# A GRU over eight cores: two products with a blended weight in place of three, in part of the warm-up

**Profile.** The page is one execution under the profiler, slowest core; times in us unless marked ns, Lnnn a source line. Parts: engine busy times, 40 slices in busy tenths (PEclk is TensorE's granted clock), DMA queues, the critical chain, the costliest instruction groups (busy, mean ns, idle before and its releaser), DMA issues.

```text
span 239.3 us, 13579 instructions; the slowest of 8 cores (235.4 to 239.3 us)
## 1 busy us (share of the span) xinstructions
PE 219.6 (92%) x6092; PEld 207.1 (87%) x6092; DVE 183.8 (77%) x418; ACT 155.6 (65%) x385; POOL 32.4 (14%) x47
## 2 busy tenths in 40 slices
PE   2399999999799998999999999999999999899994
PEld 1278787999788997899899999999999999899993
DVE  1376699589787886889777786897869877888886
ACT  3366887387868777785867556666548656476741
POOL 0000000022222231242200000000013320232210
PEclk9999999999999999999999999999999999999999
DMA  6999999000000000000000000000000000200010
GB/s 111 234 307 336 326 328 315 9 3 3 5 0 5 3 7 3 4 5 3 5 3 5 7 3 3 5 3 5 7 3 7 3 5 3 95 3 5 3 73 22
DMA packets 5531, 13.61 MB, mean 57 GB/s; under 512 B 608, under 2 KB 3808, under 8 KB 4704
## 3 DMA queue, kind: packets, MB, share of 16 engines
q1 hardware_dynamic: 5184, 12.70, 17.1%
q10 hardware_dynamic: 288, 0.01, 0.1%
HBM read 11.66 MB, written 1.05 MB: 53 GB/s over the span
## 4 chain that ended last, share of the span: by engine, by line
PE 77%; DVE 9%; ACT 5%; issue 4%; DMA 3%; SPq 0%; DVEq 0%; ACTq 0%
PE own_bank L935 36%; PE past_bank L935 25%; PE spare L1042 4%; PE spare L1045 4%; PE spare L1048 4%; PE spare L935 3%; DMA x_own<-x_own_in 3%; DVE h_hi L688 2%; DVE taken L682 2%; ACT cand L417 1%; ACT past_hi L473 1%; DVE peaks L650 1%; ACT w_store L406 1%; DVE w_store L600 0%; DVE hist L692 0%
## 5 line engine op out<-in xcount | busy, mean ns | idle before, releaser
L935 PE MATMUL own_bank<-h_hi,w_store 128*128 128x65 f16 x1392 | 51.5, 193 | 4.0 <-DVE h_hi L719 2.4
L935 PEld LDWEIGHTS own_bank<-h_hi,w_store 128*128 128x128 f16 x1392 | 46.3, 97 | 5.6 <-issue 5.2
L935 PE MATMUL past_bank<-past_hi,w_store 128*128 128x64 f16 (+1 forms) x1248 | 49.1, 194 | 0.7 <-issue 0.4
L935 PEld LDWEIGHTS past_bank<-past_hi,w_store 128*128 128x128 f16 x1248 | 42.2, 98 | 1.1 <-issue 1.0
L935 PE MATMUL past_bank<-past_h,w_store 128*128 128x64 f16 x912 | 35.6, 194 | 0.6 <-issue 0.2
L460 ACT ACTIVATE own_bank<-x_sums 128x260 f32<-128x260 f32 x84 | 32.3, 391 | 4.4 <-DVE x_sums L611 2.4
L935 PEld LDWEIGHTS past_bank<-past_h,w_store 128*128 128x128 f16 x912 | 30.6, 98 | 1.4 <-issue 0.8
L935 PE MATMUL own_bank<-rh_hi,w_store 128*128 128x65 f16 x688 | 25.5, 193 | 1.4 <-DVE rh_hi L666 1.2
L935 PEld LDWEIGHTS own_bank<-rh_hi,w_store 128*128 128x128 f16 x688 | 23.0, 97 | 2.0 <-issue 1.8
L682 DVE SCALAR_TENSOR_TENSOR taken<-cand,z_gate 128x260 f32<-128x260 f32 x28 | 12.0, 430 | 15.6 <-ACT cand L417 15.3
L417 ACT ACTIVATE cand<-own_bank 128x260 f32<-128x260 f32 x28 | 10.7, 384 | 19.5 <-PE own_bank L935 19.5
(11 more groups left out here) (100 smaller groups left out, 367.2 us busy)
## 6 DMA issues: line engine op xcount, KB each, us to landing
ring<-w_in SPq DMA_DIRECT2D x6, 1024.0 KB, 13.6
ring<-x_past_in SPq DMA_DIRECT2D x4, 780.0 KB, 10.5
ring<-w_in SPq DMA_DIRECT2D x4, 256.0 KB, 8.3
x_own<-x_own_in SPq DMA_DIRECT2D x2, 272.0 KB, 7.3
x_own<-x_own_in SPq DMA_DIRECT2D x1, 544.0 KB, 8.3
out<-y SPq DMA_DIRECT2D x1, 512.0 KB, 3.6
out<-y SPq DMA_DIRECT2D x1, 384.0 KB, 3.8
out<-y SPq DMA_DIRECT2D x1, 128.0 KB, 1.7
```

What stands on the lines that cost most here:

```text
L935: return nc.tensor.matmul(dst, weights, v, start=False, stop=True, skip_group_check=True)
```

**Timings so far.**

- time, median of 3: 240.21 us (239.52 to 242.58)
- the profiled execution's own time: 241.17 us
- its span (slowest of 8 cores): 239.3 us (the cores 235.4 to 239.3)
- granted TensorE clock: 0.996 to 1.0 on every core
- TensorE busy, matmuls: 219.6 us (92%) x6092
- VectorE busy: 183.8 us (77%) x418
- ScalarE busy: 155.6 us (65%) x385
- chain that ended last, by engine: PE 77%, DVE 9%, ACT 5%, issue 4%, DMA 3%

**Task.**

```python
# B = 2 sequences, T = 2048 steps, 512 features, 512 hidden; CHUNK_SIZE = 4
do_prop = ((t + 1) % CHUNK_SIZE == 0) & (t < T - 1)
def step(h, inp):
    x_t, prop = inp
    comb = concatenate([x_t, h])
    z = sigmoid(comb @ Wz + bz)
    r = sigmoid(comb @ Wr + br)
    h_cand = tanh(concatenate([x_t, r * h]) @ Wh + bh)
    h_new = (1.0 - z) * h + z * h_cand
    h_next = where(prop, tanh(h_new @ Wp + bp), h_new)   # the "pass"
    return (h_next, h_new)
_, ys = scan(step, h0, (xs, do_prop))
out = x + ys
```

**Patch.** At steps 14, 15 and 16, and in the passes after steps 12 and 16, own uses two products: the high weight times the high state, and a blended weight (high + 65 x low, fp16) times a low state that is formed as 65/64 of the state minus its high part. The seeds of these steps are scaled by 65/64 and the activations' scale undoes it. On TensorE the blended products are separate groups, and past's groups are placed anew around them. VectorE makes the blended weights of four blocks in eight half-block instructions: two in the start-up section, two behind step 4, one each behind steps 1, 2, 3 and 8; they are kept in memory that is not in use at that time. Seven of the fourteen weight maxima stay on VectorE, at steps 12 and 13 and from 20 on; the other seven become sums of squares on ScalarE, behind steps 18, 19, 21, 22, 23, 25 and 26. Maxima of the inputs and weights at steps 1 to 4 and 14 to 16 are gone from there.

```diff
-FULL_FROM, PASS_FULL_FROM = 14, 12
...
+LOW_FROM, PASS_LOW_FROM = 14, 12
+THREE_FROM, PASS_THREE_FROM = 17, 20
...
+POOL_KEEPS_TO = LOW_FROM
+BLEND_SHIFT = 2.0 ** 6
+BLEND = 1.0 + 1.0 / BLEND_SHIFT
...
+BLEND_ORDER = [P_BLOCK, H_BLOCK + R, H_BLOCK + Z, H_BLOCK + C]
...
-PEAK_STEPS = [1, 2, 3, 4, PASS_FULL_FROM] + list(range(PASS_FULL_FROM + 1, LAST))
-PAST_PEAKS = [17, 18, 19, 21]
...
+BLENDS_AT = {1: [(H_BLOCK + R, 0)], 2: [(H_BLOCK + R, 1)], 3: [(H_BLOCK + Z, 0)], 4: [(H_BLOCK + Z, 1), (H_BLOCK + C, 0)], 8: [(H_BLOCK + C, 1)]}
+W_PEAK_STEPS = [12, 13, 20, 22, 23, 24, 27]
+X_PEAK_STEPS = [25, 26]
+PAST_PEAK_STEPS = [17, 18, 19, 21]
+SQUARE_STEPS = [18, 19, 21, 22, 23, 25, 26]
+W_PEAKS, SQUARES = len(W_PEAK_STEPS), len(SQUARE_STEPS)
...
-TALLIES = 3
+TALLIES, FLAGS = 3, 5
...
+        w_blend = {P_BLOCK: y_blends[:, 0], H_BLOCK + R: y_blends[:, 1], H_BLOCK + Z: ring_blends[:, 0], H_BLOCK + C: ring_blends[:, 1]}
+        squared = ring[:, 1, 0:BLOCK // 2].rearrange("p (k n) -> p k n", k=HALF)
         y_part = sb("y_part", [P, KT, CHUNKS])
 
         peaks, ranges = sb("peaks", [P, PEAKS]), sb("ranges", [P, RANGES])
...
+        def blends(n):
+
+            return LOW_FROM <= n < THREE_FROM
+
+        def pass_blends(n):
+
+            return PASS_LOW_FROM <= n < PASS_THREE_FROM
+
...
                 act.wait_ge(own_summed[g], n)
-                nc.scalar.activation(dst[:], own_sums[g], func, scale=1.0 / SUM_SCALE).then_inc(own_done[g], 1)
...
-                nc.scalar.activation(dst, bias_seed[:, PR].unsqueeze(2).to_broadcast(list(dst.shape)), ACT.Copy).then_inc(p_seeded[j], 1)
+                blended = j == 0 and pass_blends(q * PROP)
+                nc.scalar.activation(dst, bias_seed[:, PR].unsqueeze(2).to_broadcast(list(dst.shape)), ACT.Copy, scale=scale_of(blended)).then_inc(p_seeded[j], 1)
...
-                nc.scalar.activation(own_sums[g], x_sums[:, g, phase, :, first:first + OWN], ACT.Copy).then_inc(seeded[g], 1)
+                nc.scalar.activation(own_sums[g], x_sums[:, g, phase, :, first:first + OWN], ACT.Copy, scale=scale_of(blends(n))).then_inc(seeded[g], 1)
...
+            def square(i):
+
+                b, half = divmod(W_PEAKS + i, 2)
+                act.wait_ge(w_lo_ready, lows_to(H_BLOCK + C))
+                act.wait_ge(square_ready, i) if i else None
+                nc.scalar.activation(squared, w_hi[:, b, half * HALF:(half + 1) * HALF], ACT.Square, accum_out=squares[:, i:i + 1]).then_inc(square_ready, 1)
...
                         seed_pass(1, j)
                 if n in PAST_SPLIT_AT:
                     split_past(PAST_SPLIT_AT[n])
+                if n in SQUARE_STEPS:
+                    square(SQUARE_STEPS.index(n))
             past_gate(C, past_cand, ACT.Tanh, LAST)
...
+            def blend_w(b, half):
+
+                dve.wait_ge(w_lo_ready, lows_to(b) - 1 + half)
+                some = slice(half * HALF, (half + 1) * HALF)
+                nc.vector.scalar_tensor_tensor(w_blend[b][:, some], w_lo[:, b, some], BLEND_SHIFT + 1.0, w_hi[:, b, some], ALU.mult, ALU.add).then_inc(w_blend_ready, 1)
...
+            def peak(i, src, axes):
                 nc.vector.tensor_reduce(peaks[:, i:i + 1], src, axes, ALU.max, apply_absolute_value=True).then_inc(peak_ready, 1)
...
+            def low_part(low, whole, high, blended):
+
+                if blended:
+                    return nc.vector.scalar_tensor_tensor(low[:], whole[:], BLEND, high[:], ALU.mult, ALU.subtract)
+                return nc.vector.tensor_tensor(low[:], whole[:], high[:], ALU.subtract)
...
+                if n >= LOW_FROM:
                     nc.vector.tensor_tensor(rh[:], r_gate[:], h[:], ALU.mult).then_inc(rh_ready, 1)
                     dve.wait_ge(rh_hi_ready, n)
-                    dve.wait_ge(rh_ready, n - FULL_FROM + 1)
-                    nc.vector.tensor_tensor(rh_lo[:], rh[:], rh_hi[:], ALU.subtract).then_inc(rh_lo_ready, 1)
+                    dve.wait_ge(rh_ready, n - LOW_FROM + 1)
+                    low_part(rh_lo, rh, rh_hi, blends(n)).then_inc(rh_lo_ready, 1)
...
                     dve.wait_ge(h_hi_ready, made + 1)
-                    nc.vector.tensor_tensor(h_lo[:], new[:], h_hi[:], ALU.subtract).then_inc(h_lo_ready, 1)
...
             split_w(P_BLOCK, 0)
             first_state()
             split_w(P_BLOCK, 1)
+            blend_w(P_BLOCK, 0)
             keep(13)
             split_w(H_BLOCK + R, 0)
             split_w(H_BLOCK + R, 1)
+            blend_w(P_BLOCK, 1)
             past_first_state()
             past_seed_next(0, Z)
...
+                    x_peak(X_PEAK_STEPS.index(n))
+                elif n in PAST_PEAK_STEPS:
+                    past_peak(PAST_PEAK_STEPS.index(n))
                 if n == LAST - 1:
                     check_ranges()
 
             past_new_state(LAST)
             dve.wait_ge(lows_counted, 1)
-            dve.wait_ge(low_flags_ready, 3)
-            nc.vector.tensor_scalar(ranges[:, PEAKS:RANGES], low_counts, 0.5, None, ALU.is_ge).then_inc(ranges_checked, 1)
+            dve.wait_ge(low_flags_ready, FLAGS)
...
+            def part_product(dst, weights, v):
+
+                for m in range(KT):
+                    for k in range(KT):
+                        last = product(dst[:, m, :], weights[:, k, m * P:(m + 1) * P], v[:, k, :])
+                return last
...
                 pe.wait_ge(h_hi_ready, states_before(n))
-                own_product(own_sums[g], H_BLOCK + g, h_hi, h_lo, n >= FULL_FROM, h_lo_ready, lows_before(n)).then_inc(own_summed[g], 1)
+                if blends(n):
+                    part_product(own_sums[g], w_hi[:, H_BLOCK + g], h_hi)
+                    return
+                own_product(own_sums[g], H_BLOCK + g, h_hi, h_lo, n >= LOW_FROM, h_lo_ready, lows_before(n)).then_inc(own_summed[g], 1)
+
+            def own_gate_blend(n, g):
+
+                if blends(n):
+                    if n == LOW_FROM:
+                        pe.wait_ge(w_blend_ready, blends_to(H_BLOCK + g))
+                    pe.wait_ge(h_lo_ready, lows_before(n))
+                    part_product(own_sums[g], w_blend[H_BLOCK + g], h_lo).then_inc(own_summed[g], 1)
...
+            def own_candidate_blend(n):
+
+                if blends(n):
+                    if n == LOW_FROM:
+                        pe.wait_ge(w_blend_ready, blends_to(H_BLOCK + C))
+                    pe.wait_ge(rh_lo_ready, n - LOW_FROM + 1)
+                    part_product(own_sums[C], w_blend[H_BLOCK + C], rh_lo).then_inc(own_summed[C], 1)
...
                     pe.wait_ge(w_lo_ready, lows_to(P_BLOCK))
                 pe.wait_ge(h_hi_ready, states_before(n) + 1)
-                own_product(p_sums(n // PROP, 0), P_BLOCK, h_hi, h_lo, n >= PASS_FULL_FROM, h_lo_ready, lows_after(n)).then_inc(own_summed[PR], 1)
...
+                    part_product(p_sums(n // PROP, 0), w_hi[:, P_BLOCK], h_hi)
+                    return
+                own_product(p_sums(n // PROP, 0), P_BLOCK, h_hi, h_lo, n >= PASS_LOW_FROM, h_lo_ready, lows_after(n)).then_inc(own_summed[PR], 1)
+
+            def own_pass_blend(n):
+
+                if pass_blends(n):
+                    if n == PASS_LOW_FROM:
+                        pe.wait_ge(w_blend_ready, blends_to(P_BLOCK))
+                    pe.wait_ge(h_lo_ready, lows_after(n))
+                    part_product(p_sums(n // PROP, 0), w_blend[P_BLOCK], h_lo).then_inc(own_summed[PR], 1)
...
                 if after_prop(n):
                     if n > 1:
                         own_pass(n - 1)
+                        if pass_blends(n - 1):
+                            fill(n, R)
+                        own_pass_blend(n - 1)
                         past_candidate(n - 1)
-                    fill(n, R)
+                    if not pass_blends(n - 1):
+                        fill(n, R)
                     fill(n, Z)
                     own_gate(n, R)
                     own_gate(n, Z)
+                    own_gate_blend(n, R)
+                    own_gate_blend(n, Z)
                     if n > 1:
                         past_pass(n - 1)
                     for u in UNITS_AT.get(n, ()):
                         x_unit(u)
                     own_candidate(n)
+                    own_candidate_blend(n)
                     fill(n, C)
                 else:
                     own_gate(n, R)
-                    past_candidate(n - 1)
-                    own_gate(n, Z)
+                    if blends(n):
+                        own_gate(n, Z)
+                        own_gate_blend(n, R)
+                        past_candidate(n - 1)
+                        own_gate_blend(n, Z)
+                    else:
+                        past_candidate(n - 1)
+                        own_gate(n, Z)
                     fill(n, R)
                     for u in UNITS_AT.get(n, ()):
                         x_unit(u)
                     own_candidate(n)
                     fill(n, Z)
+                    own_candidate_blend(n)
```

(97 more changed lines are left out.)

9 lines of the change are left out of this document (6 added, 3 removed).

**Predicted.** The prediction took TensorE's order to set the time in the steps that change, with groups 0.48 us apart. From 240.2 us it took 3.9 us of gain and added 3.6 us of loss: 239.9 us, range 237.2 to 242.4 us.

**After the run.** Change in run time: +0.57%.

The changed kernel took 241.97 us (median of 42 runs) and the kernel before 240.18 us (42 runs); the ratio of the two is 1.0057, with a 95% interval of 1.0041 to 1.0074. It is slower by 0.57%, or 1.4 us. (In some executions part of the cores had a lower clock; the ratios leave these out, the medians do not.) The profiled execution took 242.23 us.

The account below looks back on a forecast made before the run.

Parts of the forecast that it names:

- the sum of the gains: Steps 14 to 16 give back 3.5 us and the later pass about 0.4 us: 3.9 us in all.
- the sums of squares on ScalarE: About 1.1 us each on ScalarE, expected to fit the slack of steps with 13 to 15 groups.
- Eleven groups of 16 matmuls go: Three groups in each of steps 14 to 16, one in each of two passes: 5.3 us of TensorE's work, partly returned.
- Each shortened step waits 0.25 us: Steps 14 to 16: three past groups (1.45 us) cover a 1.73 us chain, about 0.25 us new waiting each.
- The pass after step 12 gains nothing, the one after step 16 gains 0.4 us: The earlier pass is bound by the chain and a maximum that stays; only the later gives about 0.4 us.
- The two blends in the start-up cost 1.65 us: Start-up: past state comes 2.4 us later less about 0.75 us of slack, so TensorE waits 1.65 us.
- Behind step 4 a second blend costs 1.2 us: Behind step 4 TensorE already waits for the state behind the maximum; a second piece adds 1.2 us.
- Behind step 8 a blend costs 0.75 us: Behind step 8 the new blend on VectorE was expected to cost 0.75 us.
- The strongest way to slower: Seven squares each delay the following reset gate 0.6 us, 4.2 us; with larger waits about 245.5 us; slower by over 2%: 0.07.
- the losses from the blends: VectorE's blends in the start-up and behind steps 4 and 8 lose 3.6 us; behind steps 1 to 3 nothing.

**Why the prediction missed: the gain on TensorE was put too high.**

**The main cause of the measured loss.** The change pays for its blended weights on VectorE, and pays more than TensorE gets back. With the eight blends taken out and all else left, the kernel took 0.9904 of the time before; with them, 1.0057. That is 1.5%, 3.7 us, of which 0.6 us are there because behind step 4 nothing at all is left where the kernel before had a maximum. By the intervals of the steps the blends cost 3.4 us against the kernel before (1.36 in the start-up, 1.50 behind step 4, 0.50 behind step 8), and the shorter products gained 2.8 us in steps 14 to 16 and nothing in the passes. Two smaller losses come on top: 0.3 us from a group that was moved into the pass after step 12, and 0.7 us in the last three steps.

**No change was forecast, at 239.9 us; it is slower, by 1.4 us.** The measured median, 241.97 us, lies inside the range of 237.2 to 242.4 us, but the difference is clear of its uncertainty and was forecast as -0.3 us. The failing step is the sum of the gains: 3.9 us were expected from steps 14 to 16 and the pass after step 16; 2.8 us came from the steps, next to none from that pass, and another pass lost 0.3. A second term, the sums of squares on ScalarE with what hangs on them at the end, had been put at nothing and measured 0.7 us.

- *Eleven groups of 16 matmuls go, 5.3 us, and not all comes back.* Right: of the 5.3 us, steps 14 to 16 gave 2.8 back, and the span as a whole did not get shorter.
- *Each shortened step waits 0.25 us because three groups of past, not four, cover the candidate chain.* Right in kind and nearly in size. With ScalarE's long split of past's input moved from behind step 14 to behind step 16, a shortened step took 6.12 us for 5.8 us of products. But the steps as they stand gave 1.04, 0.84 and 0.90 us, together 2.8 where 3.5 us had been forecast: the split of 1.51 us ahead of the reset gate of step 15 cost 0.25 us there, and at the end of step 14, on the core read, TensorE waited 0.24 us for past's state, which VectorE makes behind the low part of the candidate's operand, and 0.21 us for own's state, 0.45 us where 0.25 had been forecast.
- *The pass after step 12 gains nothing, the one after step 16 gains 0.4 us.* Missed at both: the first lost 0.27 us and the second gave 0.05. The new order puts past's reset fill between the two products of the pass. After step 12 that fill waits 0.70 us for VectorE to copy its seed; after step 16 it waits for nothing, and its own 0.48 us stand ahead of the last product. With the fill alone put back behind the candidate, step 13 came after 7.08 us and not 7.46, and step 17 after 9.20 us and not 9.59. Against the kernel before that is a gain of 0.1 and 0.4 us, close to the nothing and the 0.4 that had been forecast; in three more kernels with the early fill step 17 took 9.40 to 9.46 us, so there its price is 0.2 to 0.4 us. That the order of the groups changed was in the diff; the prediction read how many groups were left and not what the moved one waits for.
- *The two blends in the start-up cost 1.65 us.* Measured 1.36 us between the first state and the first candidate, and gone with these two alone left out (17.23 us again; the whole kernel then took 1.0005 of the time before, with an interval of 0.9974 to 1.0036). The mechanism is right, and the slack, put at 0.75 us, was 1.0 us on the core read: of the 2.44 us of the two blends VectorE took up 0.70 in idle time, so past's first state came 1.74 us later, counted from own's first state, and before the change it had been ready 0.31 us ahead of TensorE's product; TensorE waited 1.42 us.
- *Behind step 4 a second blend costs 1.2 us.* Measured 1.50 us, and 1.6 to 2.1 us in four more kernels that have both blends there. Its own length is 1.14 us of it. GpSimd has a part in the rest, which is read from the timelines and not isolated: its 0.67 us instruction on past's state ended only behind both blends, 3.49 us after its start, on five cores, and on the other three the two blends took 2.82 us instead of 2.35.
- *Behind step 8 a blend costs 0.75 us.* Measured 0.50 us, and 0.27 us against the same kernel without blends. In the kernel before, the pass there already waited for ScalarE, which was splitting past's input, and part of the blend fits into that wait. The timeline of ScalarE and VectorE at that pass, core 4, before the change:

```profile
89.16 1.52 ACT L473 ACTIVATE past_hi<-ring 128x1560 f16<-128x1560 f32 x1
90.57 0.38 ACT L441 ACTIVATE prop<-spare 128x260 f32<-128x260 f32 x1
...
90.98 0.23 DVE L619 SCALAR_TENSOR_TENSOR prop<-prop,marks,begin_state 128x4 f32<-128x4 f32 x1 [1.26 <-ACT prop L441]
```

- *The squares on ScalarE, about 1.1 us each, fit its slack.* Right but for the end. Each took 1.04 us and 0.19 us for reading the sum. In steps 18 to 25 the intervals came to 0.15 us less than before in all. In the short steps 26 to 28 the change lost 0.67 us; with squares of four elements the 0.20 us of step 26 went, 0.14 us belong to two more checks on VectorE, and the 0.33 us of step 27 were anything from 0 to 0.33 us in five kernels with whole squares, for a reason that stays open.
- *The strongest way to slower: each square holds up the next reset gate by 0.6 us, seven times 4.2 us.* It did not come about: at step 26 the gate started 0.9 us later and the step took 0.20 us more, since a maximum on VectorE and TensorE's order had held that step before.

So the losses from the blends were forecast at 3.6 us and came to 3.4 us; that this sum is so near is in part luck, as the piece behind step 4 cost 0.3 us more and the other two 0.3 us less each. The gains were forecast at 3.9 us and came to 2.8 less 0.2 for the two passes; and 0.7 us at the end had not been forecast. -0.3 us became +1.4 us, by the intervals and by the ratio.

**What to carry to other kernels.**

When work goes from one engine and the price is paid on another, lay both against the step in which they stand: here of 5.3 us of TensorE's work that went, 2.8 came back in the steps and nothing in the passes. VectorE's 1.2 us pieces cost 1.5 us behind step 4, where a state waited behind them, 0.5 us or less behind step 8, where that state already waited for a third engine, and 0.05 us behind steps 1 to 3, where a maximum of the same length had stood. When a diff moves an instruction ahead of a product that the critical chain needs, ask for every operand it waits for, seeds included. And a later piece of a long instruction moved out of one wait may only find the next: ScalarE's split, moved two steps later, gave back 0.4 us in two steps and took 0.35 us in the third.

**What the runs showed of the hardware.**

- VectorE and GpSimd got in each other's way when VectorE ran a long instruction with two inputs. GpSimd's past_kept (0.67 us before) took 3.49 us on five of the eight cores while two blends ran one behind the other, and 1.60 or 1.61 us on the other three, where in turn the two blends took 2.82 or 2.83 us instead of 2.35. A maximum of the same length, which reads one input, stood at that place before, and GpSimd's instruction took 0.67 us beside it. Beside the single blends behind steps 2, 3 and 8 it took 1.53 or 1.54 us on all eight cores, and with the eight blends left out 0.67 to 0.74 us. The Trainium skill, SBUF — State Buffer, "SBUF: two separate sides", says that the two engines take a shared pair of ports as an exclusive lock for a whole instruction, VectorE when it has two SBUF inputs and GpSimd's instruction reads SBUF; the trace agrees, with the numbers above.
- A blend with all its operands in fp16 took 1.22 us for 1024 elements per row (1216 ns median of the four into y), as long as the split of the same operation with an fp32 source (1218 ns). The Trainium skill, VectorE: DVE Perf Modes, "The perf-mode tier table", has tensor_tensor on bf16 data at twice its fp32 rate; scalar_tensor_tensor on fp16 shows no such gain here.
- The sums of squares came with 14 more instructions on ScalarE (399 for 385), seven squares and seven reads of the sum, so changing between them and the gates' functions added no other ScalarE instruction.
